# Low weight halves of a feed-forward layer examined earlier, their products in block 0 behind the branch, and latent parts in a ring of 4

## What was changed

The low halves of the weights are examined on the raw weights, before any split: as a float32 number's low 16 bits, read as 16-bit integers at a stride of two. For seven of the 11 parts VectorE takes their maximum, for four ScalarE their sum, between the heads of the last output projection. The flag is made from these at the start of feed-forward block 0; TensorE runs the flag's small product within the first weight part and loads the flag before the first branch, so that the low products of block 0 stand behind the branch too. The sums of magnitudes on ScalarE are gone. The low parts are still made in block 0: four of them on GpSimd, seven on VectorE. The high and low parts of the latent heads lie in rings of 4 buffers in place of 2, in every block.

```diff
+POOL_PARTS = (3, 5, 7, 9)
+DVE_PARTS = tuple(c for c in range(IC) if c not in POOL_PARTS)
+RING = 4
...
+    with ExitStack() as s0:
+        q_rope = sb("q_rope", [P, TB, HH], stack=s0)
+    o_parts = sb("o_parts", [P, 2 * RING, TB], F32R)
+    o_hi, o_lo = ([o_parts[:, RING * k + i, :] for i in range(RING)] for k in range(2))
+    with ExitStack() as s4:
+        rot = [sb(f"rot{i}", [GR, GROUPS, 2, R], stack=s4) for i in range(2)]
+    halves = sb("low_halves", [P, WR], BF16)
...
-    def split_low(dve, c):
-
-        dve.wait_ge(whi_ok, c + 1)
-        dve.tensor_tensor(ffn["lo"][:, c, :], ffn["raw"][:, c, :], ffn_high(ffn, c).bitcast(F32),
-                          ALU.subtract).then_inc(wlo_ok, 1)
+    def split_low(eng, c, done):
+
+        eng.wait_ge(whi_ok, c + 1)
+        eng.tensor_tensor(ffn["lo"][:, c, :], ffn["raw"][:, c, :], ffn_high(ffn, c).bitcast(F32),
+                          ALU.subtract).then_inc(done, 1)
+
+    def low_halves(c):
+
+        return ffn["raw"][:, c, :].bitcast(U16).rearrange("p (x t) -> p x t", t=2)[:, :, 0]
+
+    def join_bits(eng, c, done):
+
+        eng.wait_ge(ffn_in[c], 16)
+        k = len(POOL_PARTS) + DVE_PARTS.index(c)
+        eng.tensor_reduce(low_mass[:, k:k + 1], low_halves(c), AX.X, ALU.max).then_inc(done, 1)
+
+    def sum_halves(act, c):
+
+        k = POOL_PARTS.index(c)
+        act.wait_ge(ffn_in[c], 16)
+        if k:
+            act.wait_ge(bits_act, k)
+        act.activation(halves[:, :], low_halves(c), ACT.Copy, accum_out=low_mass[:, k:k + 1]).then_inc(bits_act, 1)
...
+        pool.wait_ge(bits_act, len(POOL_PARTS))
+        for c in POOL_PARTS:
+            split_low(pool, c, wlo_pool)
...
         def high_latent(b, h):
-            if h >= 2:
-                act.wait_ge(oh_mm, c16(b, h - 1))
-                act.wait_ge(ol_ok, c16(b, h - 1))
-            act.activation(o_hi[h % 2][:, :], q_lat[:, h % 2, :, h // 2], ACT.Copy).then_inc(oh_ok, 1)
+            if h >= RING:
+                act.wait_ge(oh_mm, c16(b, h - RING + 1))
+                act.wait_ge(ol_ok, c16(b, h - RING + 1))
+            act.activation(o_hi[h % RING], q_lat[:, h % 2, :, h // 2], ACT.Copy).then_inc(oh_ok, 1)
...
-            high_latent(b, 0)
-            high_latent(b, 1)
+            for h in range(RING):
+                high_latent(b, h)
             if not last:
                 split_compressed(b + 1)
-            for h in range(2, H):
+            for h in range(RING, H):
                 high_latent(b, h)
+                if last and h % 3 == 0:
+                    sum_halves(act, POOL_PARTS[(h - 6) // 3])
                 if last and h % 3 == 2 and h >= 8:
                     split_high(act, (h - 8) // 3)
...
         def low_latent(b, h):
             dve.wait_ge(oh_ok, c16(b, h + 1))
-            if h >= 2:
-                dve.wait_ge(o_mm, c16(b, h - 1))
-            dve.tensor_tensor(o_lo[h % 2][:, :], q_lat[:, h % 2, :, h // 2], o_hi[h % 2][:, :].bitcast(F32),
+            if h >= RING:
+                dve.wait_ge(o_mm, c16(b, h - RING + 1))
+            dve.tensor_tensor(o_lo[h % RING], q_lat[:, h % 2, :, h // 2], o_hi[h % RING].bitcast(F32),
                               ALU.subtract).then_inc(ol_ok, 1)
...
-            low_latent(b, 0)
-            low_latent(b, 1)
+            for h in range(RING):
+                low_latent(b, h)
             if not last:
                 split_compressed(b + 1)
-            for h in range(2, H):
+            for h in range(RING, H):
                 low_latent(b, h)
-                if last and h % 3 == 0 and h >= 9:
-                    split_low(dve, (h - 9) // 3)
+                if last and h % 2 == 1 and (h - RING) // 2 < len(DVE_PARTS):
+                    join_bits(dve, DVE_PARTS[(h - RING) // 2], bits_dve)
+            if last:
+                for c in DVE_PARTS[(H - RING) // 2:]:
+                    join_bits(dve, c, bits_dve)
...
-        def low_products(first, some_low, products):
-
-            if first:
-                products()
+        def flag_product():
+
+            pe.wait_ge(any_step, 2)
+            pe.matmul(ps[0:1, 3, 0:1], low_any[:, :], low_any[:, :], start=True, stop=True).then_inc(any_mm, 1)
+
+        def take_flag():
+            pe.wait_ge(flag_ok, 1)
+            return pe.value_load(low_flag[0:1, 0:1], min_val=0, max_val=P)
+
+        def low_part_made(c):
+            if c in POOL_PARTS:
+                pe.wait_ge(wlo_pool, POOL_PARTS.index(c) + 1)
             else:
-                with pe.If(some_low != 0):
-                    products()
+                pe.wait_ge(wlo_dve, DVE_PARTS.index(c) + 1)
 
         def body(b, first, last_block, some_low):
             pe.wait_ge(ln.lo_ok, c4(b, NLT))
             for c in range(IC):
                 if first:
-                    pe.wait_ge(wlo_ok, c + 1)
+                    pe.wait_ge(whi_ok, c + 1)
 
                 def product(which, part, xs, k, **flags):
                     return pe.matmul(ps[:, 2 * which + c % 2, 0:TB], wt(part, c, which, k), xs[:, k, :],
                                      skip_group_check=True, **flags)
 
                 def with_low():
+                    if first:
+                        low_part_made(c)
                     for which in range(2):
                         for k in range(KC):
                             product(which, "lo", xT_hi, k, start=False, stop=False)
@@ -1417,7 +1460,12 @@
                         product(which, "hi", xT_lo, k, start=(k == 0), stop=False)
                     for k in range(KC - 1):
                         product(which, "hi", xT_hi, k, start=False, stop=False)
-                low_products(first, some_low, with_low)
+                    if first and c == 0 and which == 0:
+                        flag_product()
+                if first and c == 0:
+                    some_low = take_flag()
+                with pe.If(some_low != 0):
+                    with_low()
...
                 for c in range(IC):
                     if m == 0:
                         pe.wait_ge(hl_ok, cI(b, c + 1))
                     product("hi", h_lo, c, start=(c == 0), stop=False)
                     if c < IC - 1:
                         product("hi", h_hi, c, start=False, stop=False)
-                low_products(first, some_low, with_low)
+                with pe.If(some_low != 0):
+                    with_low()
                 product("hi", h_hi, IC - 1, start=False, stop=True).then_inc(d_mm, 1)
...
-        def mass(c):
-
-            act.wait_ge(wlo_ok, c + 1)
-            if c:
-                act.wait_ge(mass_ok, c)
-            act.activation(ffn["unread"][:, :], w_lo[:, c, :].bitcast(F32), ACT.Abs,
-                           accum_out=low_mass[:, c:c + 1]).then_inc(mass_ok, 1)
...
         def low_parts():
 
-            dve.wait_ge(mass_ok, IC)
+            dve.wait_ge(bits_act, len(POOL_PARTS))
+            dve.wait_ge(bits_dve, len(DVE_PARTS))
             dve.tensor_scalar(low_mass[:, :], low_mass[:, :], 0.0, None, ALU.not_equal).then_inc(any_step, 1)
             dve.wait_ge(any_step, 1)
             dve.tensor_reduce(low_any[:, :], low_mass[:, :], AX.X, ALU.max).then_inc(any_step, 1)
+
+        def low_flag_out():
+
+            dve.wait_ge(any_mm, 1)
+            dve.tensor_copy(low_flag[:, :], ps[0:1, 3, 0:1]).then_inc(flag_ok, 1)
+            for c in DVE_PARTS[:2]:
+                split_low(dve, c, wlo_dve)
...
-                if first and c + EARLY < IC:
-                    split_low(dve, c + EARLY)
+                if first and c + 2 in DVE_PARTS[2:]:
+                    split_low(dve, c + 2, wlo_dve)
...
+        low_parts()
+        low_flag_out()
         body(0, True, False)
```

More of the change, by code:

```diff
@@ L25 @@
 I32 = mybir.dt.int32
+U16 = mybir.dt.uint16
 BF16 = mybir.dt.bfloat16
@@ L142, in build @@
             ffn["hi_front"] = sb("hi_front", [P, FRONT, WR], F32R, places)
-            ffn["unread"] = sb("unread", [P, WR], F32, places)
         w = {}
@@ L159, in build @@
                 setup = build_setup(nc, block, sem, a, w, ps, ident, table, rows, rowsT32, four32, ln_q, qc_mm, fetch)
-                shared = build_attention(nc, block, ctx, a, w, ffn, ps, ident, table, x1, rows, rowsT32, four,
+                shared = build_attention(nc, block, ctx, a, w, ffn, ps, ident, table, x1, rows, rowsT32, four, low_mass,
                                          ln_q, ln_f, sums, qc_mm, fetch, setup)
@@ L700, in finish, with build_attention @@
             sp.wait_ge(s, 32 * BLOCKS)
-def build_attention(nc, block, ctx, a, w, ffn, ps, ident, table, x1, rows, rowsT, four, ln, ln_f, sums, qc_mm, fetch, setup):
+def build_attention(nc, block, ctx, a, w, ffn, ps, ident, table, x1, rows, rowsT, four, low_mass, ln, ln_f,
+                    sums, qc_mm, fetch, setup):
     def sb(name, shape, dt=F32, stack=ctx):
@@ L722, in build_attention @@
     ktr = [sb(f"key_ropeT{i}", [P, GROUPS * GR]) for i in range(2)]
-    q_rope = sb("q_rope", [P, TB, HH])
```

(42 more changed lines are left out.)

## The program it belongs to

```python
# attention: out = (attn @ v) for 16 heads of 128, then
return out @ W_o
# x = x + attention(layernorm(x), ...)

# feed-forward: gate_w, up_w (1408 x 512) and down_w (512 x 1408) hold -1, 0 or 1
g = jnp.einsum('th,ih->ti', xf, gate_w) * gate_s
u = jnp.einsum('th,ih->ti', xf, up_w) * up_s
hdn = jax.nn.silu(g) * u
out = jnp.einsum('ti,hi->th', hdn, down_w) * down_s
# x = x + out
```

## Baseline

| | |
|---|---|
| time, median of 3 runs | 779.44 us (776.15 to 779.57) |
| profiled execution | 781.95 us, its span 780.2 us |
| TensorE matmul busy | 733.5 us (94%) |
| VectorE busy | 452.6 us (58%) |
| ScalarE busy | 408.0 us (52%) |
| GpSimd busy | 198.0 us (25%) |
| chain that ended last, by engine | TensorE 77%, VectorE 9%, ScalarE 5%, DMA 5% |
| mean granted TensorE clock | 0.986 of full speed |

### One profiled run, no edit

One profiled execution on the slowest core, in us unless ns is written; L12 is line 12 of the kernel. 1 busy time (PEld: TensorE's weight loads), 2 busy tenths in 40 slices (PEclk: granted clock), 3 DMA queues, 4 the chain that ended last, 5 costly groups with the idle time before them and its releaser, 6 DMA issues.

```text
span 780.2 us, 18039 instructions
## 1 busy us (share of the span) xinstructions
PE 733.5 (94%) x7102; PEld 687.7 (88%) x7102; DVE 452.6 (58%) x944; ACT 408.0 (52%) x899; POOL 198.0 (25%) x330
## 2 busy tenths in 40 slices
PE   4989789989998999999998999989999999999997
PEld 4878669779987999779987999779999999999997
DVE  2889845755567356745666547846682453636242
ACT  4878635664457445664467445756676232323231
POOL 1656652614053402604063404330000000000000
PEclk9999979999999999999999999989999999999999
DMA  8899964054313432144303432074201202021011
GB/s 282 254 345 305 300 197 104 11 132 89 87 36 106 90 80 68 33 108 91 90 28 112 89 76 70 4 283 196 68 1 34 69 1 80 21 67 34 28 58 34
DMA packets 46358, 81.19 MB, mean 104 GB/s; under 512 B 5483, under 2 KB 30107, under 8 KB 46283
## 3 DMA queue, kind: packets, MB, share of 16 engines
q1 hardware_dynamic: 40796, 53.67, 25.9%
q0 software_dynamic: 5488, 26.50, 10.0%
HBM read 57.26 MB, written 11.28 MB: 88 GB/s over the span
## 4 chain that ended last, share of the span: by engine, by line
PE 77%; DVE 9%; ACT 5%; DMA 5%; issue 2%; POOL 1%; SPq 0%; DVEq 0%; POOLq 0%
PE ps L1405 18%; PE ps L1108 12%; PE ps L971 11%; PE ps L1437 9%; PE ps L1113 6%; PE ps L1046 4%; PE ps L186 3%; PE ps L1019 3%; DMA ctx_raw<-ctxT_dram 2%; DMA kv_table<-tab 2%; ACT q_lat L1151 2%; PE ps L981 2%; PE ps L1010 2%; PE ps L1035 1%; DVE prob_wide L1248 1%
## 5 line engine op out<-in xcount | busy, mean ns | idle before, releaser
L1258 DVE TENSOR_TENSOR o_lo<-q_lat,o_hi 128x320 fp32r<-128x320 f32 x80 | 69.8, 880 | 82.9 <-ACT o_hi L1159 79.6
L1108 PE MATMUL ps<-o_hi,wvo_hi 128*128 128x320 f32 x320 | 97.5, 315 | 1.8 <-ACT o_hi L1159 1.8
L1159 ACT ACTIVATE o_hi<-q_lat 128x320 fp32r<-128x320 f32 x80 | 65.9, 830 | 62.9 <-PE ps L1108 61.9
L1108 PE MATMUL ps<-o_hi,wvo_lo 128*128 128x320 f32 x320 | 96.4, 312 | 0.0
L1489 ACT ACTIVATE silu<-ps,ffn_scale 128x320 f32<-128x320 f32 x55 | 29.0, 527 | 97.5 <-PE ps L1405 97.5
L910 POOL TENSOR_TENSOR rot_c<-gathered,cosq 128x192 f32<-128x192 f32 x40 | 25.0, 624 | 167.7 <-PE ps L981 149.3
L1540 DVE SCALAR_TENSOR_TENSOR hidden<-ps,ffn_scale,silu 128x320 f32<-128x320 f32 x55 | 30.2, 549 | 60.5 <-ACT silu L1489 52.8
L1108 PEld LDWEIGHTS ps<-o_hi,wvo_hi 128*128 128x128 f32 x320 | 61.2, 191 | 2.3 <-ACT o_hi L1159 2.0
L1108 PEld LDWEIGHTS ps<-o_hi,wvo_lo 128*128 128x128 f32 x320 | 61.1, 191 | 0.3
L1113 PE MATMUL ps<-o_lo,wvo_hi 128*128 128x320 f32 x320 | 60.4, 310 | 0.0
L524 PE MATMUL ps<-wkv,ctx_hi 128*128 128x384 f32 x192 | 54.5, 395 | 5.0 <-ACT ctx_hi L386 5.0
(11 more groups left out here) (171 smaller groups left out, 1878.5 us busy)
## 6 DMA issues: line engine op xcount, KB each, us to landing
ctx_raw<-ctxT_dram SPq DMA_DIRECT2D x16, 722.0 KB, 7.9
gathered<-key_rows SPq DMA_DIRECT2D x240, 47.2 KB
head_w<-head_w_dram SPq DMA_DIRECT2D x16, 576.0 KB, 5.4
ffn_raw<-ffn_w_dram POOLq DMA_DIRECT2D x11, 768.0 KB, 12.9
kv_table<-tab POOLq DMA_DIRECT2D x16, 288.0 KB, 6.8
rows<-x_dram SPq DMA_DIRECT2D x5, 640.0 KB, 5.2
residual<-x_dram SPq DMA_DIRECT2D x20, 160.0 KB, 2.4
x_rows<-residual SPq DMA_DIRECT2D x20, 160.0 KB, 2.0
```

What stands on the lines that cost most here:

```text
L1108: last = pe.matmul(ps[:, 4 + m, 0:TB], w[wt][:, h, cols], o_hi[h % 2][:, :], start=(h == 0 and n == 0), stop=False, skip_group_check=True)
L1159: act.activation(o_hi[h % 2][:, :], q_lat[:, h % 2, :, h // 2], ACT.Copy).then_inc(oh_ok, 1)
L1258: dve.tensor_tensor(o_lo[h % 2][:, :], q_lat[:, h % 2, :, h // 2], o_hi[h % 2][:, :].bitcast(F32), ALU.subtract).then_inc(ol_ok, 1)
```

## Forecast, written ahead of the run

TensorE was taken to set the end in block 0, with VectorE and the residual's round trip limiting the first stage. 8 us plus 1.6 us in each of three outputs, less 0.5, gave 12.3 us: 767.1 us, between 761 and 774.

## Measured

New time over old: 0.9853, so faster.

The changed kernel takes 765.12 us, median of 4 runs (763.53 to 768.88), against 777.8 us (774.99 to 779.57) of the kernel before: a ratio of 0.9853, 95% interval 0.9811 to 0.9896. That is about 11 us less by the ratio, 12.7 us between the two medians. Its profiled execution took 765.55 us, near its median; the profiled execution of before, 781.95 us, lies 4 us above the median of before, so the two profiles are compared by stages here and not by their spans.

What follows compares the result with a forecast made beforehand.

Steps and rivals of the forecast that it cites:

- a skipped branch costs nothing: TensorE in feed-forward blocks: matmuls keep 0.147 us each whether or not a branch is passed in each weight part.
- 19.4 us of TensorE's path fall away: Feed-forward block 0: the 132 low products skipped, 19.4 us of path, not all of it coming back as time.
- the output projection keeps its pace: Last output projection: two low latents and one reduction on VectorE, 3.3 us, fit beside 24 matmuls, 3.52 us.
- The strongest way to slower: Strided 16-bit reads cost double on VectorE and ScalarE: projection loses 13 us, first branches half a microsecond each, 787 us; slower 0.04.
- up to the hidden part 2 almost nothing is gained: Block 0's first stage: the attention residual's store and load, ending near 558.4 us, does not shorten; almost no gain until then.
- 8 us gained by the end of the first down output: Block 0 through its first down output: 8 us gained, VectorE setting part of the pace with splits of 1.75 us.
- 1.6 us in each of the other three outputs: Block 0's down projection, the three later outputs: 11 products fewer in each, 1.6 us gained per output.
- 0.5 us lost on the flag's way to TensorE: Block 0: getting the flag to TensorE costs about 0.5 us, taken off the 12.8 us gained.
- Block 0 as a whole: Feed-forward block 0, all four down outputs: 12.8 us gained less about 0.5 us for the flag, 12.3 us.
- the largest term, the products: Feed-forward block 0: 132 low products, whose low halves are zero, skipped on TensorE, 19.4 us of path.
- The first stage's term: Block 0 up to the end of the first down output: 8 us gained.

## Looking back

### Why the prediction was right

The forecast was 767.1 us, 12.3 us less; 765.12 us was measured, a ratio of 0.9853 (0.9811 to 0.9896). The main cause is what was forecast: with these weights the change skips 132 matmuls in feed-forward block 0, where TensorE set the end without a gap. With the products made to run and all the rest of the change kept, the kernel took 779.14 us, no faster than the 777.02 us of before; and the kernel before with only these products left out took 767.05 us, against 776.19 us of before in the same set of runs.

- Forecast: a skipped branch costs nothing, and 19.4 us of TensorE's path fall away. Right: its busy time fell by 19 us (733.5 to 714.3), and a down output with its branch took 0.149 us per matmul, against 0.148 without one.
- Forecast: the output projection keeps its pace with the examination in it. Right: the strided 16-bit reduction took 1.76 us against the 1.75 us estimated, and each head still took 1.76 us. The strongest way to slower, reads at double cost, did not come about: neither on VectorE nor on ScalarE (1.48 us for a part, as for a high split of the same part).
- Forecast: up to the hidden part 2 almost nothing is gained, because the residual's store and load are waited for. Right: that part starts 14.2 us after attention's end, 14.9 us before. Even with no low split at all the round trip still stood in the chain.
- Forecast: 8 us gained by the end of the first down output, with VectorE's splits at 1.75 us each. This term was mis-sized, and its step was wrong: 5.0 us were gained (45.8 to 40.8 us). The prediction counted VectorE as if GpSimd's four new splits were free. Four VectorE instructions that began during one of them waited until it was done, 6.5 us in all; with GpSimd's splits left out the stage took 35.3 us, 10.5 less than before, and the kernel 760.72 us. So the forecast 8 us was too low for a VectorE that makes only its seven splits, and too high for VectorE beside GpSimd. The page "SBUF — State Buffer" of the Trainium skill, section "Who interferes with whom", states this rule: a VectorE instruction with two SBUF inputs contends with a GpSimd instruction that reads SBUF, and the second to issue waits until the first is done. The trace agrees: a split of 1.75 us took 4.52 us and ended 1.6 us after GpSimd's; the diff alone, which puts two-input subtractions on both engines in one stage, pointed to it.
- Forecast: 1.6 us in each of the other three outputs, 4.8 us. Right: 5.15 us.
- Forecast: 0.5 us lost on the flag's way to TensorE. About right: TensorE waited 0.23 us for the examination's result and 0.15 us before it went on behind the flag.
- Block 0 as a whole gave 10.2 us (61.8 to 51.6), where 12.3 was forecast, and the times show 11 to 13 us. The 1 to 2.5 us between are not explained.

The profiled execution of the changed kernel reached block 0 6.2 us earlier than the one before. About half of that is there before any ring buffer is written; the first matmuls of attention's output projection, before and after, start at 172.6 and 169.6 us:

```profile
L1108 PE MATMUL ps<-o_hi,wvo_hi x320: 307/308/632, 172.6 to 544.1; 128*128 128x320 f32 x160
L1136 PE MATMUL ps<-o_parts,wvo_hi x320: 307/307/551, 169.6 to 537.9; 128*128 128x320 f32 x160
```

The kernel before without the products starts it at 173.6 us, the four other kernels that keep most of the change at 167.8 to 169.0. From there to block 0 old and new take alike: 372.4 and 369.6 us without the change, 369.2 to 371.5 us in the five with all or most of it. So the ring does not shorten attention, and with the latent parts back in a ring of 2 block 0 was reached at the same time (538.4 us against 538.8). The diff changes no instruction of the stretch ahead of the first output projection, only where buffers lie. TensorE's granted clock from 100 to 115 us was 0.78 and 0.73 in the two and 0.87 to 1.00 in the five. With one profile of each kernel, whether the head start is chance or comes with the change stays open. It can hide a gain of the size that is not explained.

So the time came out within 2 us of the forecast because the largest term, the products, was right. The first stage's term was 3 us too large, and the 1 to 2.5 us that are not explained made up for part of that: this share of the agreement is luck.

### What to carry to other kernels

When work is taken from the engine that sets the end, ask for each stage which engine holds it next: here three outputs of the down projection gave back all of their removed matmuls, and the first stage less than half, because VectorE and a round trip through memory took over. Work moved to idle GpSimd is not free if it reads SBUF beside two-input instructions of a VectorE that is about to become the bottleneck: four splits of 3.5 us on GpSimd made VectorE 6.5 us busier, and without them the kernel was 4.4 us faster. On VectorE itself the four would have taken 4 x 1.75 = 7.0 us (an estimate; that kernel was not run), so moving them bought next to nothing. To tell what a bundle of edits earns, undo its main part and keep the rest: 779.14 us against 777.02 showed in one experiment that the rest of it together paid nothing, though not that each piece of the rest is worthless.

### What the runs showed of the hardware

A VectorE instruction that is held up by GpSimd does not show as idle time with a releaser: its own duration grows (0.48 to 2.76 us, 1.75 to 4.52 us), so the stage looks busy. The holding up went both ways: the first GpSimd split began at 545.57 us, while a VectorE split ran from 544.62 to 546.37, and took 4.20 us in place of 3.46 to 3.52. A VectorE instruction that read one of its two inputs from PSUM was not held up: the residual's add at 551.48 us took 0.69 us, its usual time, in the middle of a GpSimd split. This agrees with the same section of the Trainium skill's "SBUF — State Buffer", by which a VectorE instruction with at most one SBUF input, outside its 2-port modes, does not contend.

TensorE's clock also fell after gaps. In the changed kernel's first stage, where TensorE was busy 34.79 of 40.80 us with gaps of up to 2.0 us, the granted clock was 0.96 on average. It fell to its lower level (1.2 GHz, a mean of 0.50 from 565 to 567 us) after the longest gap, with TensorE busy again, and was back at 1.00 from 569 us. With GpSimd's splits left out and shorter gaps (1.5 us at most) it was 1.00. In the kernel with the latent parts in a ring of 2 again it stayed at 1.00 through the first stage, with gaps as long (2.1 us), and fell on the down output behind it, which took 4.80 us in place of 3.27. These are one profile each; what it takes is not shown.
